# Retention with feed-forward: decay multiplied into queries and keys as they leave PSUM, and score blocks split between a mask on VectorE and a copy on ScalarE

**Profiler page.** One profiled execution on the slowest core, in us unless ns is written; L12 is line 12 of the kernel. 1 busy time (PEld: TensorE's weight loads), 2 busy tenths in 40 slices (PEclk: granted clock), 3 DMA queues, 4 the chain that ended last, 5 costly groups with the idle time before them and its releaser, 6 DMA issues.

```text
span 835.7 us, 34704 instructions
## 1 busy us (share of the span) xinstructions
PE 740.8 (89%) x15040; PEld 619.7 (74%) x15040; DVE 675.8 (81%) x2197; ACT 422.7 (51%) x946; POOL 347.2 (42%) x356
## 2 busy tenths in 40 slices
PE   4899998999899999999999899899989899999973
PEld 3778777878777777777778777777877777777762
DVE  6777688887988887787997879888798887978756
ACT  2355664455456443565454456545546545456610
POOL 6412234442634344253452534444263443526341
PEclk9799999999999998999999999999999999999996
DMA  4010000010000100001000100000000000000000
GB/s 156 3 29 3 2 3 3 4 27 3 28 2 3 28 3 27 3 2 28 18 12 3 28 3 28 3 2 28 3 29 3 2 29 2 28 3 15 2 15 25
DMA packets 19479, 13.34 MB, mean 16 GB/s; under 512 B 768, under 2 KB 18560, under 8 KB 19328
## 3 DMA queue, kind: packets, MB, share of 16 engines
q1 hardware_dynamic: 17600, 9.54, 3.8%
q10 hardware_dynamic: 1728, 1.59, 0.6%
HBM read 6.93 MB, written 4.19 MB: 13 GB/s over the span
## 4 chain that ended last, share of the span: by engine, by line
PE 61%; DVE 21%; ACT 9%; issue 7%; POOL 2%; DMA 1%; DVEq 0%; ACTq 0%; POOLq 0%
PE F L457 15%; PE R L416 15%; DVE Z L669 7%; ACT hid L597 5%; PE RET L446 4%; PE F L295 4%; ACT z_h L531 3%; PE RET L437 3%; DVE kx L787 3%; PE F L303 3%; PE R L299 3%; PE R L303 2%; PE F L299 2%; PE F L296 2%; DVE S L821 2%
## 5 line engine op out<-in xcount | busy, mean ns | idle before, releaser
L997 POOL TENSOR_TENSOR rs<-vv,power 128x4 f32<-128x4 f32 (+1 forms) x144 | 124.8, 892 | 423.0 <-DVE vv L675 352.9
L582 ACT COPY vx<-vt 32x128 f32<-32x128 f32 x512 | 150.7, 294 | 8.1 <-DVE hbias L720 2.5
L457 PEld LDWEIGHTS F<-w,hid 128*128 128x128 f32 x1024 | 118.5, 194 | 39.3 <-ACT hid L597 39.3
L457 PE MATMUL F<-w,hid 128*128 128x128 f32 x1024 | 124.6, 281 | 24.9 <-ACT hid L597 24.9
L416 PEld LDWEIGHTS R<-q_in,kx 32*128 32x128 f32 x4096 | 122.7, 189 | 27.1 <-issue 20.8
L531 ACT ACTIVATE z_h<-F 128x512 fp32r<-128x512 f32 x64 | 37.9, 593 | 204.2 <-PE F L303 204.2
L416 PE MATMUL R<-q_in,kx 32*128 32x64 f32 (+1 forms) x4096 | 129.1, 274 | 11.3 <-DVE half_state L803 8.9
L597 ACT ACTIVATE hid<-F,f1bias 128x512 f32<-128x512 f32 x128 | 84.5, 685 | 80.0 <-PE F L299 79.7
L821 DVE TENSOR_TENSOR S<-R,con 128x768 f32<-128x768 f32 x128 | 116.6, 953 | 6.2 <-PE R L416 6.0
L993 POOL TENSOR_TENSOR X<-X,row 128x512 f32<-128x512 f32 x64 | 82.2, 1285 | 23.0 <-DVE Z L669 23.0
L669 DVE TENSOR_SCALAR Z<-X,mv,rs 128x128 f32<-128x128 f32 x192 | 67.8, 414 | 5.0 <-POOL rs L997 0.5
(11 more groups left out here) (110 smaller groups left out, 1378.7 us busy)
## 6 DMA issues: line engine op xcount, KB each, us to landing
xin<-x_dram SPq DMA_DIRECT2D x16, 256.0 KB, 3.4
out_dram<-OUT SPq DMA_DIRECT2D x16, 256.0 KB, 2.4
w<-ffn_w_dram ACTq DMA_DIRECT2D x2, 512.0 KB, 7.3
wp<-proj_w_dram ACTq DMA_DIRECT2D x1, 512.0 KB, 4.9
row<-rows_dram SPq DMA_DIRECT2D x1, 512.0 KB, 9.2
con<-consts_dram SPq DMA_DIRECT2D x1, 418.0 KB, 5.3
wo_in<-reto_w_dram SPq DMA_DIRECT2D x1, 128.0 KB, 6.2
ws_in<-sign_w_dram SPq DMA_DIRECT2D x1, 64.0 KB, 6.7
```

Of the source, the lines that this page charges most:

```text
L457: mm = nc.tensor.matmul(F2[:, t * P:(t + 1) * P], hid[:, c, t, :], w2[:, fly, c, :], start=(c == 0), stop=(c == HC - 1), skip_group_check= ...
L582: ins = nc.scalar.copy(vx[j * CHUNK:(j + 1) * CHUNK, :, c, :, j * DH:(j + 1) * DH], v[:, :, :, j, :])
L997: nc.gpsimd.tensor_tensor(dst, src, power[:, 0:dst.shape[1]], ALU.pow).then_inc(done, 1)
```

**Starting point.**

- time, median of 3 runs (lowest, highest): 841.04 us (838.82, 842.32)
- time of the profiled execution; its span: 837.45 us; 835.7 us
- TensorE matmul, busy: 740.8 us (89%)
- VectorE, busy: 675.8 us (81%)
- ScalarE, busy: 422.7 us (51%)
- GpSimd, busy: 347.2 us (42%)
- chain that ended last: TensorE 61%, VectorE 21%, ScalarE 9%, issue 7%
- GELU, L597, 128x512, x128: 84.5 us, mean 685 ns; idle before it 80.0 us, 79.7 for TensorE's L299
- kt multiply, L777, 128x512 from PSUM, x32: 21.9 us, mean 684 ns
- query multiply, L770, 128x512 from SBUF, x32: 27.4 us, mean 855 ns
- q_in, k_in, v_in, xo_in, L548, 128x512: 32 each, mean 687 or 688 ns

**Task.**

```python
def _forward(x, ...):                       # D[h, n, m] = gamma[h] ** (n - m) for n >= m, else 0
    for i in range(N_LAYERS):
        ln_x = layer_norm(x, ln1_g[i], ln1_b[i])
        q, k, v, xo = split(ln_x @ proj_w[i] + proj_b[i], 4)
        scores = einsum('bhld,bhmd->bhlm', q, k) * D[None]
        ret = einsum('bhlm,bhmd->bhld', scores, v)
        x = x + (ret * silu(xo)) @ reto_w[i] + reto_b[i]
        h = layer_norm(x, ln2_g[i], ln2_b[i])
        x = x + gelu(h @ ffn1_w[i] + ffn1_b[i]) @ ffn2_w[i] + ffn2_b[i]
    return layer_norm(x, lnf_g, lnf_b)

x = x + _forward(_layernorm(x), ...)
x = x + clip(_layernorm(x) @ where(w >= 0, 1, -1).T * scale + bias, -100, 100)
```

**Change tried.** The product of scores and decay factors into gamma^n on the queries and gamma^-m on the keys. The change has VectorE add the bias and multiply by these as it reads the projections from PSUM (`decayed`), so that ScalarE no longer writes q_in and k_in; keys by token are transposed from the decayed keys and copied by ScalarE. Scores then need only the causal mask, and only in the 32 x 32 blocks on the diagonal. Columns are reordered so that in each half of a tile 64 diagonal columns come before 32 others. VectorE masks the diagonal columns, ScalarE copies the others, for two tiles at a time: first VectorE on banks 0 and 1 with ScalarE on banks 2 and 3, then, each waiting for the other's first part, the other way round. The copies of the first two tiles stand between the second and the third GELU in ScalarE's queue. The projection of xo and the transposes of v and k change places on TensorE.

```diff
-S_AT = [sum(DEPTH[:c]) for c in range(CHUNKS)]
 S_TILE = sum(DEPTH)
 S_HALF = S_TILE // HALVES
+S_DIAG = HALF
+S_AT = [c // PAIR * S_HALF + (1 - c % PAIR) * CHUNK for c in range(CHUNKS)]
...
-                        pe.wait_ge(masked, r.count(TILES, 0))
+                        pe.wait_ge(masked, r.count(QUAD, 0))
+                        pe.wait_ge(copied, r.count(QUAD, 0))
...
-                    pe.wait_ge(proj_out, r.count(OUTS, 2))
-                    transposes(R[1], k_in).then_inc(tm_t, 1)
-                    pe.wait_ge(proj_out, r.count(OUTS, 3))
+                    pe.wait_ge(proj_out, r.count(2, 1))
                     transposes(R[2], v_in).then_inc(tm_t, 1)
+                    pe.wait_ge(kd_ok, r.count(1, 1))
+                    transposes(R[1], kd).then_inc(tm_t, 1)
...
-                    pe.wait_ge(proj_out, r.count(OUTS, 1))
+                    pe.wait_ge(qd_ok, r.count(1, 1))
...
-                        pe.wait_ge(masked, r.count(TILES, pair * PAIR))
+                        pe.wait_ge(masked, r.count(QUAD, PAIR))
+                        pe.wait_ge(copied, r.count(QUAD, PAIR))
...
-                                    q_in[quad(g), t, c * CHUNK:c * CHUNK + w],
+                                    qd[quad(g), t, c * CHUNK:c * CHUNK + w],
...
-                    pe.wait_ge(masked, r.count(TILES, t + 1))
+                    if t % PAIR == 0:
+                        pe.wait_ge(masked, r.count(QUAD, t // PAIR * PAIR + PAIR))
+                        pe.wait_ge(copied, r.count(QUAD, t // PAIR * PAIR + PAIR))
...
+                if has_r:
+                    project(r, 3)
                 if has_r and has_f:
                     whole_sums()
                 if has_r:
                     by_token()
                 if tail is not None:
                     last_product()
-                if has_r:
-                    project(r, 3)
...
                     if j == KX_DVE:
-                        act.wait_ge(proj_out, r.count(OUTS, 2))
-                    ins = nc.scalar.activation(kx[:, :, j, :], k_in[:, :, :].rearrange("p t (c n) -> p (t c) n", c=CHUNKS),
+                        act.wait_ge(kd_ok, r.count(1, 1))
+                    ins = nc.scalar.activation(kx[:, :, j, :], kd[:, :, :].rearrange("p t (c n) -> p (t c) n", c=CHUNKS),
                                                ACT.Copy, scale=con[:, C_JM + j:C_JM + j + 1])
                     if j == QUAD - 1:
                         ins.then_inc(kx_act, 1)
 
                 def values():
 
+                    act.wait_ge(tm_t, r.count(2, 1))
+                    nc.scalar.activation(vt[:, :, :], by_tile(R[2]), ACT.Copy).then_inc(vt_ok, 1)
+
+                def keys_by_token():
                     act.wait_ge(tm_t, r.count(2, 2))
-                    nc.scalar.activation(vt[:, :, :], by_tile(R[2]), ACT.Copy).then_inc(vt_ok, 1)
+                    nc.scalar.activation(kt[:, :, :], by_tile(R[1]), ACT.Copy).then_inc(kt_ok, 1)
+
+                def copy_scores(pair, h):
+
+                    banks = slice(PAIR, QUAD) if h == 0 else slice(0, PAIR)
+                    if h == 0:
+                        act.wait_ge(scored, r.count(PAIR, pair + 1))
+                        if r.past():
+                            act.wait_ge(ret_done, r.count(TILES, pair * PAIR + PAIR - TILES))
+                    else:
+                        act.wait_ge(masked, r.count(QUAD, pair * PAIR + 1))
+                    for n in range(PAIR):
+                        t = pair * PAIR + n
+                        src, dst = RB[:, banks, n * S_TILE:(n + 1) * S_TILE], S[t][:, banks, :]
+                        ins = nc.scalar.activation(halves(dst)[:, :, :, S_DIAG:], halves(src)[:, :, :, S_DIAG:],
+                                                   ACT.Copy)
+                    ins.then_inc(copied, 1)
 
                 def spread_values(c):
...
                     nc.scalar.activation(z4_t[:, :], F[1][:, :], ACT.Copy).then_inc(z4_tok, 1)
 
                 if has_r:
-                    projection(r, 1)
                     projection(r, 2)
                 if tail is not None:
                     last_transposed()
                 if has_r:
+                    projection(r, 3)
                     values()
-                    projection(r, 3)
+                    keys_by_token()
                 if has_f:
                     z2_high()
...
                     for j in range(KX_DVE, QUAD):
                         keys(j)
                 if has_f:
-                    for n in range(HC):
-                        gelu(n)
+                    gelu(0)
+                    gelu(1)
+                if has_r:
+                    copy_scores(0, 0)
+                    copy_scores(0, 1)
+                if has_f:
+                    gelu(2)
+                    gelu(3)
                 if has_r and not has_f:
                     act.wait_ge(prep, PREP_ALL)
                 if has_r:
                     for c in range(CHUNKS):
                         spread_values(c)
+                    copy_scores(1, 0)
+                    copy_scores(1, 1)
                     if not r.final:
                         z1_high(r.after(1))
-                        projection(r.after(1), 0)
 
             act.dma_start(wp[:, :, :], proj_w.rearrange("l p n -> p l n")).then_inc(first_params, 16)
             act.dma_start(col[:, :], columns).then_inc(first_params, 16)
...
+                def decayed(dst, n, at):
+                    b = r.layer * OUTS + n
+                    dve.wait_ge(projected, r.count(OUTS, n + 1))
+                    return nc.vector.scalar_tensor_tensor(
+                        out=dst[:, :, :], in0=by_tile(R[n]), scalar=pbias[:, b:b + 1],
+                        in1=over_tiles(con[:, at:at + P]), op0=ALU.add, op1=ALU.mult)
+
                 def decayed_queries():
-                    dve.wait_ge(proj_out, r.count(OUTS, 1))
                     if r.past():
                         dve.wait_ge(ret_done, r.count(TILES, 0))
-                    nc.vector.tensor_tensor(qd[:, :, :], q_in[:, :, :], over_tiles(con[:, C_DQ:C_DQ + P]),
-                                            ALU.mult).then_inc(qd_ok, 1)
-
-                def keys_by_token():
-                    dve.wait_ge(tm_t, r.count(2, 1))
+                    decayed(qd, 0, C_DQ).then_inc(qd_ok, 1)
+
+                def decayed_keys():
                     if r.past():
-                        dve.wait_ge(summed, r.count(1, 0))
-                    nc.vector.tensor_tensor(kt[:, :, :], by_tile(R[1]), over_tiles(con[:, C_DK:C_DK + P]),
-                                            ALU.mult).then_inc(kt_ok, 1)
+                        dve.wait_ge(tm_t, r.count(2, 0))
+                        dve.wait_ge(kx_act, r.count(1, 0))
+                    decayed(kd, 1, C_DK).then_inc(kd_ok, 1)
 
                 def keys(j):
 
                     if j == 0:
-                        dve.wait_ge(proj_out, r.count(OUTS, 2))
+                        dve.wait_ge(kd_ok, r.count(1, 1))
                         if r.past():
                             dve.wait_ge(scored, r.count(PAIR, 0))
-                    k = k_in[:, :, :].rearrange("p t (c n) -> p (t c) n", c=CHUNKS)
+                    k = kd[:, :, :].rearrange("p t (c n) -> p (t c) n", c=CHUNKS)
                     ins = nc.vector.tensor_scalar(kx[:, :, j, :], k, con[:, C_JM + j:C_JM + j + 1], None, ALU.mult)
                     if j == KX_DVE - 1:
...
 
-                def mask(t):
-
-                    if r.past():
-                        dve.wait_ge(ret_done, r.count(TILES, t + 1 - TILES))
-                    dve.wait_ge(scored, r.count(PAIR, t // PAIR + 1))
-                    at = t % PAIR * S_TILE
-                    decay = con[:, C_CM:C_CM + QUAD * S_HALF].rearrange("p (g n) -> p g n", g=QUAD)
-                    nc.vector.tensor_tensor(
-                        S[t][:, :, :].rearrange("p g (h n) -> p g h n", h=HALVES),
-                        RB[:, :, at:at + S_TILE].rearrange("p g (h n) -> p g h n", h=HALVES),
-                        decay.unsqueeze(2).to_broadcast([P, QUAD, HALVES, S_HALF]), ALU.mult).then_inc(masked, 1)
+                def mask(pair, h):
+
+                    banks = slice(0, PAIR) if h == 0 else slice(PAIR, QUAD)
+                    if h == 0:
+                        dve.wait_ge(scored, r.count(PAIR, pair + 1))
+                        if r.past():
+                            dve.wait_ge(ret_done, r.count(TILES, pair * PAIR + PAIR - TILES))
+                    else:
+                        dve.wait_ge(copied, r.count(QUAD, pair * PAIR + 1))
+                    causal = con[:, C_CM:C_CM + S_DIAG].unsqueeze(1).unsqueeze(1).to_broadcast(
+                        [P, PAIR, HALVES, S_DIAG])
+                    for n in range(PAIR):
+                        t = pair * PAIR + n
+                        src, dst = RB[:, banks, n * S_TILE:(n + 1) * S_TILE], S[t][:, banks, :]
```

(35 more changed lines are left out.)

**Forecast.** The prediction took one chain per turn, 32 turns long, through scores, feed-forward products, GELU and retention, as the bound. Later GELUs cost 67 us, shorter masks return 10: 841 + 57 = 898 us, 80% range 864 to 920.

**After the run.** Change in run time: +3.6%.

The changed kernel takes 872.29 us (median of 5 runs, 868.86 to 882.09) against 841.04 us (5 runs, 837.23 to 845.25): ratio 1.0355, 95% interval 1.0303 to 1.0407, 31 us more. That is the direction forecast and inside the range, but half of the +57 us that were summed.

A forecast was written before the change was run, and what follows sets the result against it.

The forecast's parts named there:

- the +57 us that were summed: Whole kernel: 67 us of later GELUs less 10 us of shorter masks, added to 841 us.
- this wait: ScalarE's queue: second copy of a pair waits for VectorE's first mask ahead of third and fourth GELU, 3.0 or 1.6 us.
- two turns were taken for all 32: Third GELU late by 1.6 us in 16 turns and about 2.6 us in the other 16: 67 us.
- time of VectorE's first mask within the turn: Front of a turn on VectorE: despite the added key multiply, the mask is reached at about the same time.
- The second cause: Front of a turn: VectorE's 0.68 us key multiply precedes second normalisation and half sums, mostly inside the same wait.
- the size forecast: End of a turn: shorter masks save some 0.3 us per turn, 10 us in the sum.
- The rival that would have ended faster: Exchange fits ScalarE's idle stretches, VectorE saves 32 x 0.5 = 16 us: 825 us; chance of faster by over 0.5%: 0.08.

The follow-up runs named there:

- first profile of the change: Profiled execution of the changed kernel itself, nothing further changed; it took 882.09 us, the slowest of its five runs.
- second profile of the change: The changed kernel measured and profiled once more, unaltered, beside the kernel before: 872.68 us, ratio 1.0391; the profiled execution took 872.94 us.
- the three kernels without the wait: Changed kernel with second copy behind the fourth GELU, 855.44 us; that plus keys with bias alone by ScalarE, 839.86; changed kernel with scores not split, 864.18.

**Why the prediction was right in its direction and too large in its sum.**

**Main cause: a copy that waits for VectorE stands ahead of two GELUs in ScalarE's in-order queue.** The prediction named this wait, and it was right. After the change ScalarE's second copy of the first score pair waits for VectorE's first pair of masks; the third and fourth GELU, and with them the second product on TensorE, which bounds the kernel there, wait behind it. TensorE's idle time before that product rose from 24.9 to 42.3 us, and ScalarE waited 39.5 us for the masks. With that one copy moved behind the fourth GELU, and nothing else changed, the idle time is 24.9 us again and the kernel takes 855.44 us in place of 872: 17 of the 31 us that the change costs.

**The step that failed: two turns were taken for all 32.** The prediction read two turns of the kernel before and put the GELU of every turn 1.6 or about 2.6 us late, 67 us in all. A step has four turns, two layers of two streams, and the two that were read are those in which VectorE comes latest to its first mask after the change. In these the forecast was near: counted from the turn's first z_h copy (the result of its first norm), the second product starts 2.63 and 1.25 us later than before. In the other two kinds it starts 0.75 and 0.70 us later, as the mask starts there 0.05 or 0.06 us after the scores and there is next to no wait. Summed turn by turn in two profiles (spans of 835.7 us before and 871.1 us after), the wait between the scores and the second product costs 20 us over 31 turns (2.01 us in six of them, 0.7 in eight, 0.13 or 0.14 in the other 17), and the longer stretch ahead of the scores 18 us: 38, not 67.

**What was said of the mask's lateness held in half of the turns.** The prediction took the time of VectorE's first mask within the turn to stay about the same. It moved by 0.10 and 0.04 us in the two kinds that it had read; in the other two it came 0.95 us earlier and 0.44 us later. After the end of the first scores the mask is late by 1.94, 0.61, 0.06 and 0.05 us in the four kinds, where it was 2.66, 1.21, 1.63 and 0.18: the scores start about 0.6 us later, the query multiply no longer stands between the half sums and the mask, and the gate multiply takes 826 ns in the mean and not 1149. This comes with the moving of the decay, for with the scores not split the mask is late by the same 1.94 and 0.61 us in the two kinds where it is late at all. Where the old lateness was kept, with the scores split but the decay left where it was, the product started 5.10, 3.66, 4.08 and 2.62 us after the scores against 2.37, 41 us in all, and the kernel took 886.10 us, slower than the whole change. Even with the old lateness in all four kinds the wait would have cost 41 us and not 67.

**The second cause was named and then set aside.** VectorE's key multiply (751 ns; the prediction had 0.68 us) stands ahead of the second normalisation, the state sum and the half sums. The prediction called its cost mostly inside the same wait. In the two kinds of turn with a long wait its sum held; in the other two the cost came on top of almost no wait, and it stays in full once the wait is gone. The stretch between the first z_h copy and the first scores grew by 0.61, 0.57, 0.61 and 0.54 us in the four kinds of turn, 18 us in all. With the decay moved and the scores not split the kernel took 864.18 us. When, in the kernel with the copy behind the GELU, ScalarE wrote the keys with their bias alone (the decay of the keys left out), the time was 839.86 us against 841.57 for the kernel before (ratio 0.9974, 0.9938 to 1.0011): with these two causes taken out nothing of the loss is left. What was gained at the end of a turn is in that kernel too (9 us in its profile), so something else costs about as much: its profile starts 4 us later, and second products at half clock and the waits ahead of them take 8 us more than before.

**What came back was the size forecast.** The prediction gave 10 us for shorter masks at the end of a turn. The stretch from the end of retention to the next turn's first z_h copy fell from 1.86 to 0.62 us in one kind of turn and by 0.2 us or less in the others, 8 us over all turns (6 of them in that kind), and the second scores and retention together by 2 us: 10 us in all.

**Two smaller terms were not in the prediction: the half clock and the start.** In the two profiles compared here (835.7 and 871.1 us) second products at half clock cost 1.8 us before (one of them) and 7.2 us after (four), and the kernel before had 2.2 us of longer GELU waits at half clock: 3 us net. And 5 us stand in the first 65 us of the kernel, in part at half clock as well: the very first scores took 3.63 us at a granted clock of 0.50, and 2.27 us before, at 0.83. The profile of every kernel but the one before has this later start, by 3.6 to 6.5 us, and the kernel without either cause has it too; why is open. So 20 + 18 - 10 + 3 + 5 = 36 us, against 35.4 us between the two spans. The clock does not explain the loss: the kernel with the copy behind the GELU and the keys written by ScalarE had a mean granted clock of 0.960, as the change had (0.961), and a span of 840.8 us.

**The rival that would have ended faster did not occur.** It had the exchange fit into ScalarE's idle stretches and VectorE's saving count in full, for 825 us. VectorE did lose 35 us of busy time, twice the 16 us of the rival, but the saving went into its waits for the second product, in the turns of either layer: 47.3 and 44.8 us before, 80.5 and 76.0 after.

**What was not tested.** The Trainium skill, "PSUM — Partial Sum Buffer", section "PSUM bank collisions raise a hardware error", says that two engines may not read one bank in the same partitions at once. No run here shows it. For that reason no kernel was run in which ScalarE and VectorE read the banks without waiting for each other, so the cost of the exchange was measured only by its place in the queue.

**What to carry to other kernels.**

When work is handed to an engine with idle time, ask what stands behind it in that engine's queue, and how late the thing it waits for comes. Here 0.45 us of copies cost up to 2 us of GELU, because they waited for another engine, and behind the GELUs they cost nothing. And read every kind of turn before multiplying: two of the four kinds gave 67 us where all four gave 38. The lateness itself is that of the kernel as it will be: the same change moved both ends of it, the mask and the scores, so the two halves of the change measured +44 and +22 us apart and +31 us together.

**What the runs showed of the hardware that was not expected.**

Two tiles' masks that were shorter by 0.4 us (1.41 in place of 1.82) took 1.24 us off the path in one kind of turn. Before, the normalisation that follows them ran into GpSimd's additions on 128x512 tiles and took 3.04 us for four tiles, two of them 0.34 us each and the two beside the additions (1.36 and 1.26 us) 1.31 and 1.30; after (the first profile of the change) it was nearly over when they began, and took 1.11. The timeline of the kernel before:

```profile
424.12 1.82 DVE L821 TENSOR_TENSOR S<-R,con 128x768 f32<-128x768 f32 x2
...
425.86 3.04 DVE L669 TENSOR_SCALAR Z<-xin,mv,rs 128x128 f32<-128x128 f32 x4
426.24 1.36 POOL L993 TENSOR_TENSOR XRB<-xin,row 128x512 f32<-128x512 f32 x1
427.55 1.26 POOL L993 TENSOR_TENSOR X<-X,row 128x512 f32<-128x512 f32 x1
```

The timeline of the kernel after:

```profile
447.38 1.41 DVE L866 TENSOR_TENSOR S<-R,con 128x256 f32<-128x256 f32 x4
...
448.71 1.11 DVE L703 TENSOR_SCALAR Z<-xin,mv,rs 128x128 f32<-128x128 f32 x4
...
449.52 1.44 POOL L1037 TENSOR_TENSOR XRB<-xin,row 128x512 f32<-128x512 f32 x1
```

The same instruction's mean over the run is 657 ns before and 499 ns after (377 in the second profile of the change), 702 with the decay alone and 520 with the split alone, so it goes with the split. The Trainium skill, "SBUF — State Buffer", section "SBUF: two separate sides", calls the port that VectorE shares with GpSimd "an exclusive lock, not a bandwidth split", held for a whole instruction; these durations agree with it.

TensorE's clock, at one or the other of two levels (1.2 and 2.4 GHz), fell in every kernel. With the split alone, in which the second product waits longest, twelve second products ran partly or wholly at half clock. In seven of them the granted clock was 0.98 or 1.00 in the microsecond before the product and 0.50 within two microseconds of its start; in all seven the product had started 3.66 or 5.10 us after the scores. The same holds for one of the four products of the change's second profile and for three of the six of its first, all at 4.38 us after the scores. In the other five, and in all ten such products of the kernel before and of the three kernels without the wait, the clock fell two microseconds or more ahead of the product. So a fall after the product had begun was seen only behind a long wait. Whether the wait makes the clock fall more often was not settled: the kernel with neither cause had four such products, and the kernel before had one.
